# Low parts of the shared expert on another engine, and a new order of products around them

## The diff under test

GpSimd's list loses the low parts of pairs 0 and 1; VectorE's list gains them. The first sorted blocks are loaded once pair 0's hidden products are done (`sh_done` of 4, beside the wait for the first half's row sends that `load_block` has), instead of once pair 1's output product is done. TensorE runs the first hidden product of pair 1 before the output product of pair 0, and that of pair 3 before the output product of pair 2; it loads the expert numbers of the first two steps before the rank product, and its wait for pair 1's added output moves behind the first block products. The lists of ScalarE and VectorE are reordered to fit.

```diff
--- before.py
+++ after.py
@@ -387,7 +387,7 @@
                 sp.wait_ge(by_copied, j + 1)
                 sp.dma_start(block_rows(ys_dram, j), y_rows[:, j % 2, :, :]).then_inc(rows_out[j % 2], 16)
 
-            sp.wait_ge(y_done, 4)
+            sp.wait_ge(sh_done, FT)
             for j in range(ROWS_IN + 2):
                 load_block(j)
             for j in range(ALL_STEPS):
@@ -512,10 +512,6 @@
                 pool.wait_ge(ew_hi, e + 1)
                 g.tensor_tensor(e_w1_lo[:, e, :, :], f32(e_w1_lo[:, e, :, :]), f32(e_w1_hi[:, e, :, :]), ALU.subtract).then_inc(ew1_lo, 1)
 
-            def shared_lo(c, u):
-                pool.wait_ge(sh_hi, nth(FT, c, u))
-                g.tensor_tensor(hT.lo[:, u, :], act32[:, u % 2, 1, :], f32(hT.hi[:, u, :]), ALU.subtract).then_inc(sh_lo, 1)
-
             def send_rows(t):
                 h, at = divmod(t, HNT)
                 if at == 0:
@@ -549,23 +545,9 @@
                 weights_lo(e)
             pool.wait_ge(zeroed, 16 * HALVES)
             send_rows(0)
-            shared_lo(0, 0)
             send_rows(1)
-            shared_lo(0, 1)
             rstd_of(OWN_STATS + 3)
-            send_rows(2)
-            shared_lo(0, 2)
-            send_rows(3)
-            shared_lo(0, 3)
-            send_rows(4)
-            send_rows(5)
-            shared_lo(1, 0)
-            send_rows(6)
-            shared_lo(1, 1)
-            send_rows(7)
-            shared_lo(1, 2)
-            shared_lo(1, 3)
-            for t in range(HNT, NT):
+            for t in range(2, NT):
                 send_rows(t)
             for t in range(NT):
                 fetch_rows(t)
@@ -837,13 +819,13 @@
             shared_hi(0, 3)
             logits_out(2)
             expert_weights_hi(9)
-            expert_weights_hi(10)
+            shared_act(1, 0)
             ffn_tokens_hi(3, 0)
             ffn_tokens_hi(3, 1)
-            shared_act(1, 0)
-            expert_weights_hi(11)
+            expert_weights_hi(10)
             shared_hi(1, 0)
             logits_out(3)
+            expert_weights_hi(11)
             logits_exp(1)
             shared_act(1, 1)
             expert_weights_hi(12)
@@ -869,10 +851,12 @@
                     block_act(j + 2)
                 if j + 1 < ALL_STEPS:
                     block_hi(j + 1)
-            for c in (2, 3):
-                for u in range(FT):
-                    shared_act(c, u)
-                    shared_hi(c, u)
+            for u in range(FT):
+                shared_act(2, u)
+                shared_hi(2, u)
+            for u in range(FT):
+                shared_act(3, u)
+                shared_hi(3, u)
 
 
         @block.vector
@@ -1343,31 +1327,37 @@
             dve.wait_ge(xo_added, 2 * PAIRS)
             shared_mul(0, 0)
             norm_stats(OWN_STATS + 3, 3)
+            shared_lo(0, 0)
             shared_mul(0, 1)
             block_experts(0)
+            shared_lo(0, 1)
             shared_mul(0, 2)
             ffn_tokens_lo(2)
+            shared_lo(0, 2)
             norm_apply(OWN_STATS + 3, 3, xn3[3])
             shared_mul(0, 3)
+            expert_weights_lo(0)
+            shared_lo(0, 3)
+            shared_mul(1, 0)
             gate_values(0)
-            expert_weights_lo(0)
+            ffn_tokens_lo(3)
             add_shared(0)
-            ffn_tokens_lo(3)
-            shared_mul(1, 0)
+            shared_lo(1, 0)
+            shared_mul(1, 1)
             expert_weights_lo(1)
-            expert_weights_lo(2)
-            expert_weights_lo(3)
-            shared_mul(1, 1)
+            shared_lo(1, 1)
+            shared_mul(1, 2)
             choose_values(1)
-            expert_weights_lo(4)
-            shared_mul(1, 2)
+            shared_lo(1, 2)
+            shared_mul(1, 3)
             choose_experts(1)
-            expert_weights_lo(5)
-            shared_mul(1, 3)
+            shared_lo(1, 3)
             places(1)
-            expert_weights_lo(6)
+            for e in range(2, 5):
+                expert_weights_lo(e)
             add_shared(1)
-            expert_weights_lo(7)
+            for e in range(5, NE):
+                expert_weights_lo(e)
             block_tokens_lo(0)
             block_tokens_lo(1)
             block_tokens_lo(2)
@@ -1387,16 +1377,26 @@
             shared_mul(2, 1)
             shared_lo(2, 1)
             shared_mul(2, 2)
+            combine(HNT)
             shared_lo(2, 2)
             shared_mul(2, 3)
+            combine(HNT + 1)
             shared_lo(2, 3)
-            for t in range(HNT, HNT + TP):
-                combine(t)
+            shared_mul(3, 0)
+            combine(HNT + 2)
+            combine(HNT + 3)
             add_shared(2)
-            for u in range(FT):
-                shared_mul(3, u)
-                shared_lo(3, u)
-                combine(HNT + TP + u)
+            shared_lo(3, 0)
+            shared_mul(3, 1)
+            combine(HNT + 4)
+            shared_lo(3, 1)
+            shared_mul(3, 2)
+            combine(HNT + 5)
+            shared_lo(3, 2)
+            shared_mul(3, 3)
+            combine(HNT + 6)
+            shared_lo(3, 3)
+            combine(HNT + 7)
             add_shared(3)
 
 
@@ -1790,27 +1790,27 @@
             transpose_x3(2, 1)
             shared_hidden(0, 3)
             router(2)
+            shared_hidden(1, 0)
             shared_out(0)
             transpose_x3(3, 0)
             transpose_x3(3, 1)
-            shared_hidden(1, 0)
+            shared_hidden(1, 1)
             router(3)
-            shared_hidden(1, 1)
             shared_hidden(1, 2)
             shared_hidden(1, 3)
+            experts = {0: experts_of(0), 1: experts_of(1)}
             rank(1)
             shared_out(1)
 
-            pe.wait_ge(sh_mul, 2 * FT)
-            pe.wait_ge(y_added, 4)
-            pe.wait_ge(ew1_lo, NE)
-            experts = {0: experts_of(0), 1: experts_of(1)}
             block_transpose(0)
             block_transpose(1)
+            pe.wait_ge(sh_mul, 2 * FT)
+            pe.wait_ge(ew1_lo, NE)
             block_hidden(0, experts[0])
             block_transpose(2)
             block_hidden(1, experts[1])
             hidden_transpose(0)
+            pe.wait_ge(y_added, 4)
             pe.wait_ge(ew2_lo, NE)
             for j in range(ALL_STEPS):
                 if j + 3 < ALL_STEPS:
@@ -1821,10 +1821,13 @@
                 if j + 1 < ALL_STEPS:
                     hidden_transpose(j + 1)
                 block_output(j, experts.pop(j))
-            for c in (2, 3):
-                for u in range(FT):
-                    shared_hidden(c, u)
-                shared_out(c)
+            for u in range(FT):
+                shared_hidden(2, u)
+            shared_hidden(3, 0)
+            shared_out(2)
+            for u in range(1, FT):
+                shared_hidden(3, u)
+            shared_out(3)
 
 
 # ---- launch: one core; inputs and output as the reference has them ----
```

## What the kernel has to compute

```python
x = x + ffn(layernorm(x))

def ffn(xf):                                   # xf: 2048 x 256
    shared_out = silu(xf @ sw1) * (xf @ sw3) @ sw2          # hidden width 512
    s = sigmoid(xf @ router_w.T)
    topk_idx = top_k(s + router_bias, 2)                    # of 8 experts
    gates = s[topk_idx] / (sum(s[topk_idx]) + 1e-9)
    y = gelu(xf @ ew1[e]) @ ew2[e]                          # per expert, hidden width 256
    return shared_out + sum over the two chosen e of gate_e * y_e
```

## The kernel as it stood

| what | before |
|---|---|
| median of 3 runs | 513.82 us (511.58 to 515.26) |
| profiled execution: time, span | 512.36 us, 510.6 us |
| busy: TensorE matmul, VectorE, ScalarE, GpSimd | 397.6, 311.8, 211.5, 177.7 us |
| chain that ended last: TensorE, VectorE, GpSimd, issue, ScalarE | 52%, 16%, 10%, 10%, 8% |
| 304 to 384 us | shared parts of pairs 0 and 1, routing of the second half, first sorted blocks |
| 384 to 460 us | sorted steps: TensorE busy 75.83 of 76 us, granted clock 1.00 |
| 460 us to the end | shared parts of pairs 2 and 3: TensorE busy 40.86 of 51 us, granted clock 0.93 |
| one low part (128 x 512) on GpSimd, on VectorE | 1.28 us, 0.69 us |
| one `shared_hidden`, 12 matmuls about 0.23 us apart | 2.8 us |

### Profiler output for the unedited kernel

The page is one execution under the profiler, slowest core; times in us unless marked ns, Lnnn a source line. Parts: engine busy times, 40 slices in busy tenths (PEclk is TensorE's granted clock), DMA queues, the critical chain, the costliest instruction groups (busy, mean ns, idle before and its releaser), DMA issues.

```text
span 510.6 us, 8297 instructions
## 1 busy us (share of the span) xinstructions
PE 397.6 (78%) x2616; PEld 353.3 (69%) x2616; DVE 311.8 (61%) x705; ACT 211.5 (41%) x554; POOL 177.7 (35%) x160
## 2 busy tenths in 40 slices
PE   2599456867887887867668569695689999999786
PEld 2477345766776676766567368684689999998666
DVE  0567926686577666776773887349155555675652
ACT  1164225635644554645545315144054444443130
POOL 2054361125222352125411386725740004422720
PEclk9699859999999799999967669588789999999997
DMA  8801439610100101010420006200444445645331
GB/s 229 284 4 22 69 52 290 222 13 15 15 11 3 22 3 22 0 18 7 99 80 1 1 0 207 82 22 22 171 138 149 141 142 174 214 136 166 92 94 41
DMA packets 63105, 44.34 MB, mean 87 GB/s; under 512 B 30067, under 2 KB 59875, under 8 KB 63075
## 3 DMA queue, kind: packets, MB, share of 16 engines
q1 hardware_dynamic: 60003, 35.55, 25.1%
q0 software_dynamic: 3072, 8.39, 5.2%
HBM read 22.48 MB, written 20.19 MB: 84 GB/s over the span
## 4 chain that ended last, share of the span: by engine, by line
PE 52%; DVE 16%; POOL 10%; issue 10%; ACT 8%; SPq 2%; DMA 2%; DVEq 0%; POOLq 0%; ACTq 0%
PE psS L291 5%; PE psS L293 5%; PE psS L292 5%; ACT c_exp L650 4%; PE psO L291 4%; POOL c_prob L479 4%; PE psO L292 3%; PE psO L293 3%; PE psM L291 3%; PE psE L1546 3%; PE psE L291 2%; PE psM L292 2%; PE psM L293 2%; PE psE L292 2%; PE psE L293 2%
## 5 line engine op out<-in xcount | busy, mean ns | idle before, releaser
L479 POOL TENSOR_TENSOR c_prob<-c_exp,c_inv 128x616 f32<-128x616 f32 x32 | 43.1, 1371 | 134.5 <-DVE c_inv L1181 73.5
L650 ACT ACTIVATE c_exp<-psS,c_neg_max 128x77 f32<-128x77 f32 x256 | 57.7, 370 | 23.3 <-DVE c_neg_max L1174 22.2
L535 POOL DMA_INDIRECT y_back<-ys_dram,slot_i x32 | 31.7, 990 | 80.4 <-DMA ys_dram<-y_rows 63.8
L1546 PE MATMUL psE<-ident,c_prob 128*128 128x128 f32 x160 | 29.4, 302 | 30.3 <-DVE c_probT_lo L883 18.3
L883 DVE TENSOR_TENSOR c_probT_lo<-psE,c_probT_hi 128x512 fp32r<-128x512 f32 (+1 forms) x48 | 28.7, 598 | 29.5 <-ACT c_probT_hi L579 29.5
L1546 PEld LDWEIGHTS psE<-ident,c_prob 128*128 128x128 f32 x160 | 19.5, 150 | 37.3 <-DVE c_probT_lo L883 29.7
L579 ACT ACTIVATE c_probT_hi<-psE 128x512 fp32r<-128x512 f32 (+1 forms) x48 | 26.0, 543 | 39.8 <-PE psE L1546 39.6
L1532 PE MATMUL psS<-mask_add,ident_b 128*128 128x308 bf16 x64 | 21.7, 339 | 20.4 <-POOL qT_lo L472 12.7
L524 POOL DMA_INDIRECT xs_dram<-xn,slot_i x32 | 32.7, 1021 | 11.7 <-issue 8.3
L1179 DVE TENSOR_REDUCE c_sum<-c_exp 128x8 f32<-128x616 f32 x32 | 25.2, 788 | 11.8 <-ACT c_exp L650 11.8
L883 DVE TENSOR_TENSOR hT_lo<-psS,hT_hi 128x512 fp32r<-128x512 f32 x24 | 16.6, 691 | 25.6 <-ACT hT_hi L579 25.6
(11 more groups left out here) (258 smaller groups left out, 1377.6 us busy)
## 6 DMA issues: line engine op xcount, KB each, us to landing
xs_dram<-xn SPq DMA_DIRECT2D x2, 3072.0 KB, 15.3
xs_rows<-xs_dram SPq DMA_DIRECT2D x24, 256.0 KB, 3.1
ys_dram<-y_rows SPq DMA_DIRECT2D x24, 256.0 KB, 2.2
e_w_lo<-in_L_ffn_ew SPq DMA_DIRECT2D x16, 256.0 KB, 5.1
x<-in_x SPq DMA_DIRECT2D x1, 1536.0 KB, 8.9
s_raw<-in_L_ffn_sw SPq DMA_DIRECT2D x3, 512.0 KB, 9.0
out_x<-x SPq DMA_DIRECT2D x3, 512.0 KB, 3.5
vb<-v_dram SPq DMA_DIRECT2D x64, 20.0 KB, 2.2
```

The costliest lines, as they stand in the source:

```text
L479: g.tensor_tensor(c_prob[:, f, 0:KEYS, :].rearrange("p k h -> p h k"), c_exp[:, f, :, :], rep(c_inv[:, f, :], 2, [P, HT, KEYS]), ALU.mult) ...
L535: g.indirect_dma_start(out=y_back[:, t % ROWS_BACK, k, :], out_offset=None, in_=ys_dram[h], in_offset=bass.IndirectOffsetOnAxis(ap=slot_i[ ...
L650: last = a.activation(c_exp[:, f, h, :], psS[:, 2 * f + h // HB, (h % HB) * KEYS:(h % HB) * KEYS + KEYS], ACT.Exp, bias=c_neg_max[:, f, h: ...
L1546: last = t_.transpose(psE[:, (g - 4 * n) * P:(g - 4 * n + 1) * P], c_prob[:, f, c * KROWS:(c + 1) * KROWS, :].rearrange("p k h -> p (k h)" ...
```

## Forecast, written ahead of the run

The prediction took TensorE's standstill before the sorted steps and in the tail as what the change acts on, the 24 steps between staying as they are. 9 + 2.9 + 0.9, some 12 to 13 us off 513.8, gave 501.5 us, range 497 to 507.

## On the chip

Change in run time: -2.6%.

The changed kernel takes 499.88 us (499.05 to 501.9) against 512.79 us for the kernel before beside it: a ratio of 0.974, 95% interval 0.971 to 0.977, 12.9 us. The profiled execution took 499.06 us with a span of 497.3 us.

The account below looks back on a forecast made before the run.

Parts of the forecast that it names:

- The wait before pair 0's output product disappears: Before the sorted steps: TensorE's 4.90 us wait for GpSimd's last low part of pair 0 was expected gone.
- the clock does not drop: Pair 0's output product, 7.9 us with its first half at the lower clock, was expected to take some 5.7 us.
- VectorE's list costs some of it: Second-half routing: four low parts of 0.69 us delay the rank product; pair 1's output product still starts 5.4 us earlier.
- the way the prediction named to a slower kernel: Eight low parts (5.5 us) on VectorE's routing chain, slowed beside GpSimd's sends, delay TensorE: 519 us; chance of slower 0.02.
- The row load and the issue behind pair 1's output product: Before the first block transpose: 3.05 us loading and 1.41 us issue move earlier, gaining 4.5 us; VectorE's low parts cost 0.8.
- The tail: From 460 us to the end: pair 3's first product fills one of two low-part waits; net 2.9 us gained.
- The last output product's clock: End of the kernel: 2.7 us more if that product keeps the upper clock, counted at a third, 0.9 us.
- the first stretch: TensorE's standstill before the sorted steps, 304 to 384 us: pair 1's output product 5.4 us earlier, net about 9 us.

## Afterwards

### Why the prediction was right, and where it was not

The main cause, 6.5 of the 15.7 us gained in the profiled execution: TensorE no longer stands still for low parts that GpSimd delivered between its row sends. Before, it waited 4.9 us for those of pair 0 and later 2.8 us for the last one of pair 1; after, neither wait is left, TensorE waits 3.7 instead of 2.6 us for VectorE in between, and pair 1's output product starts 6.5 us earlier (51.0 instead of 57.5 us behind the first rank product, a point ahead of the change from which all such times are counted here). With the low parts back on GpSimd and the old order of products together, that start was at 57.5 again (after 4.7 us of waiting for GpSimd and 5.6 for VectorE) and the kernel took 503.7 us, against 499.6 us with the low parts back alone. The rest came from a row load and an issue taken out of the chain of waits (3.8 us), from the tail (2.8 us) and from the clock of the last output product (2.6 us).

The forecast was 501.5 us, 12 to 13 us less; 499.9 was measured, 12.9 us less than the kernel before beside it, and 496.8 against 513.5 on another chip. By its steps:

- **The wait before pair 0's output product disappears: held. That the clock does not drop: missed.** The prediction took the drop for a consequence of the wait, and counted 7 us up to this point, 2.2 of them for the clock. But the clock fell ahead of the wait even in the kernel before: it was at 0.50 from 320.40 us on, and TensorE ran out of work only at 320.60. In all nine traces it was at 0.50 by the end of the router product of 24 matmuls of 8 columns or within 0.2 us of it. In the changed kernel the product behind the router, pair 1's first hidden product, therefore took 4.4 us instead of 2.8; with pair 0's output product that is 10.0 us instead of 10.8, so 0.8 us came from the clock. In all 5.9 us were gained there (before, both products and the transposes of pair 3 were done at 38.9 us; after, at 33.0). No run left the router product out, so that it makes the clock fall is argued from the place of the fall and not shown.
- **What gains it.** The prediction counted the move to VectorE and the new order together. Each alone is enough: with the low parts on GpSimd and the new order the kernel took 499.6 us, the time of the change; with the low parts on VectorE and the old order 496.1 us, beside 496.8 for the change in the same rounds. Pair 1's output product started at 57.5 us with neither, at 52.2 with the new order alone, at 50.2 and 50.4 with VectorE alone, and at 51.0 with both.
- **VectorE's list costs some of it: held, with too much taken off.** Pair 1's output product was put 5.4 us earlier; it came 6.5 us earlier. Of the 5.9 us gained with the first wait, 3.9 were left at the second rank product, and the wait of 2.8 us for GpSimd behind it, which the prediction did not name, went too. The low parts in the routing list, the way the prediction named to a slower kernel, cost nothing: with them back on GpSimd the second rank product came 1.6 us later. The likely reason: that way counted on VectorE being slowed beside GpSimd's row sends, but what the traces show stretched are some small operations of VectorE beside GpSimd's low parts, which the change takes away. A cast on the way to that product took 1.74 us before and 1.42 with the low parts back on GpSimd, and 0.19 after the change.
- **The row load and the issue behind pair 1's output product, 4.5 us, less 0.8 us behind VectorE: the sum held.** From that product's start to the first block product it is 15.4 us before and 11.6 after, 3.8 us less. The load itself is half of it: with the load alone put back late that distance was 13.5 us, 1.9 more, and the kernel took 501.7 us. The other 1.9 us were not isolated; the 1.4 us of issue that stood behind the load, where TensorE now has its expert numbers earlier, is the likely bulk.
- **The tail, 2.9 us: held.** From pair 2's first hidden product to the last output product it is 34.35 us before and 31.53 after, 2.8 us less; with the tail alone in the old order the wait came back and the kernel took 503.4 us.
- **The last output product's clock, counted at a third of 2.7 us: too small for the profiled execution.** There it kept the upper clock and took 5.9 us instead of 8.5. Over the traces with the new tail it took 5.9 in five, 7.5 and 8.7 us in the other two, so this term belongs to the execution as much as to the change.

So 6.5 + 3.8 + 2.8 + 2.6 us were gained in the profiled execution, less 2.8 us by which the untouched part ahead happened to run longer: 12.9 of the 13.3 us between the spans. That the total came so close to the forecast is in part luck: the longer untouched part took back what the last output product gained beyond its 0.9 us and the first stretch beyond its 5.4.

The Trainium skill, page "TensorE: Matmul & The Clock Gate", Part 1, says that "the default state is throttled, and activity releases the throttle". The trace agrees in part, and where it does not the measurement decides: in the kernel before the clock rose from 0.50 to 0.99 while TensorE was busy, but in both kernels it had fallen with TensorE busy, in the changed one right behind 2.66 of 2.66 us. The same part says that the number of matmuls at the lower clock differs from run to run of one kernel; the last output product, at 5.9 to 8.7 us in kernels with the same tail, agrees.

### What to carry to other kernels

Here an engine waited for a late helper, and either a faster helper or an independent product in front of the wait removed it; doing both paid once, so undo them one at a time and together before crediting either. Before a lower clock is put down to a wait, see which of the two came first: here the clock fell 0.2 us ahead of it. Taking a load out of the chain is worth only the distance to whatever ends next (here 1.8 us of 3.1, with VectorE's last low parts behind it). Compare traces from a point ahead of the change: the untouched first 300 us varied by 4 us, more than some of the effects.

### What the runs showed of the hardware

- TensorE's granted clock fell with no idle time before it: 0.98 in a router product of 24 matmuls of 8 columns (busy 2.66 of 2.66 us), 0.62 in the 12 matmuls of 512 columns behind it. With the output product behind the router product instead, and 0.5 us of wait, it was 0.50 there. In the kernel before it was at 0.50 by 320.40 us, 0.2 us ahead of the wait of 4.9 us.
- The same 48 matmuls at the end, behind a wait of 2.9 us each time, took 5.9 us in five traces with the new tail, and 7.5 and 8.7 us in two others.
- Some small operations of VectorE that met a 1.28 us subtraction on GpSimd ended only with it: a cast of 128x64 took 1.74 us in the kernel before (ending 0.06 us behind the subtraction) and 1.42 us with the low parts back on GpSimd (0.05 us behind), and 0.19 us in the changed kernel, where GpSimd had no such subtraction.
